# Gated attention and expert layer: causal masks in 64-row tiles, operand building a batch ahead, and normalising in pairs of units

## What was changed

The mask of a half unit's diagonal blocks was two products of 128 rows by 256 columns, one for each head's bank. It becomes four products of 64 rows by 128 columns; the mask of a 128x128 block is factored over 64 rows, and the two heads use the upper and the lower 64 rows, like the products that follow. q and k pieces stand in two buffers, one for each parity of the batch, and GpSimd builds a whole batch of k, then of q, during the batch before; batch 0's q is built on VectorE. GpSimd reads k straight from the context (the copy kin is gone) and copies the values. VectorE normalises two units (8 heads) at once, with the gate folded into the reciprocal, and GpSimd adds the residual. The bodies of the attention are unrolled by the program that builds them in place of a hardware loop over pairs. The masks come with a DMA load of their own.

```diff
+def diagonal_masks():
+    k, n, at = np.arange(ROWS)[:, None], np.arange(ROWS)[None, :], np.arange(P)[None, :]
+    last, first = k == ROWS - 1, k == 0
+    spread = [(at == k) & ~last,
+              ((at == k + ROWS) & ~last) | (last & (at < ROWS)),
+              ((at == k) & ~first) | (first & (at >= ROWS)),
+              (at == k + ROWS) & ~first]
+    edge = [np.where(last | (n > k), MASKED, 0.0), np.where(first | (k > n), MASKED, 0.0)]
+    half = np.concatenate([x.astype(np.float32) for x in spread + edge], axis=1)
+    return np.concatenate([half, half], axis=0).astype(np.float32)
...
-            def build_q(b, half):
-                if not isinstance(b, int) or b > 0:
-                    pool.wait_ge(t2_done, UPB * (b - 1) + 2 * half + 2).then_inc(pool_passed, 1)
+            def tiles(b):
+                return bass.ds(TPB * b, TPB)
+            def build_q(b, odd):
+                if not isinstance(b, int) or b > 1:
+                    pool.wait_ge(t2_done, UPB * (b - 1)).then_inc(pool_passed, 1)
                 pool.wait_ge(qhat_ready, b + 1).then_inc(pool_passed, 1)
-                parts(b, half, qhat, qrest, qcat, ((0, 1, 3), (3, 1, 2), 5), q_step, q_built)
-            def build_k(b, half):
-                if not isinstance(b, int) or b > 0:
-                    pool.wait_ge(t_done, UPB * (b - 1) + 2 * half + 2).then_inc(pool_passed, 1)
-                pool.wait_ge(kin_ready, b + 1).then_inc(pool_passed, 1)
-                parts(b, half, kin, krest, kcat, ((1, 2, 3), (2, 2, 2), 0), k_step, k_built)
+                parts(b, qhat[:, :, :].rearrange("p n (h d) -> p (n h) d", d=DH), qrest, qcat[:, odd, :, :, :],
+                      ((0, 1, 3), (3, 1, 2), 5), q_step, q_built)
+            def build_k(b, odd):
+                if not isinstance(b, int) or b > 1:
+                    pool.wait_ge(t_done, UPB * (b - 1)).then_inc(pool_passed, 1)
+                if isinstance(b, int) and b == 1:
+                    pool.wait_ge(cr_in, 16)
+                parts(b, cs[:, tiles(b), :].rearrange("p n (h d) -> p (n h) d", d=DH), krest, kcat[:, odd, :, :, :],
+                      ((1, 2, 3), (2, 2, 2), 0), k_step, k_built)
+            def make_v(b, odd):
+                if not isinstance(b, int) or b > 1:
+                    pool.wait_ge(av_done, UPB * (b - 1)).then_inc(pool_passed, 1)
+                g.tensor_scalar(vcat[:, odd, :, :, 0:DH].rearrange("p n h d -> p (n h) d"),
+                                cs[:, tiles(b), :].rearrange("p n (h d) -> p (n h) d", d=DH), 1.0, 1.0,
+                                ALU.mult, ALU.mult).then_inc(v_ready, 1)
...
+            def residual(b, pair):
+                m = 2 * b + pair
+                pool.wait_ge(o_read, m + 1)
+                columns = slice(pair * 2 * HPU * DH, (pair + 1) * 2 * HPU * DH)
+                rows = xs[:, tiles(b), columns].rearrange("p n (u c) -> p u n c", u=2)
+                g.tensor_tensor(rows, onorm[:, pair, :, :].rearrange("p (u n) c -> p u n c", u=2), rows,
+                                ALU.add).then_inc(x1_ready, 1)
             pool.wait_ge(half_set, 1)
+            pool.wait_ge(c0_in, 16)
+            pool.wait_ge(krows_set, 1)
             build_k(0, 0)
             power(0)
-            build_q(0, 0)
-            build_k(0, 1)
+            make_v(0, 0)
...
-            def body(b):
+            def body(b, odd):
                 for j in range(UPB):
-                    if j == 0 and exists(b):
-                        build_q(b, 1)
-                        if exists(b + 1):
-                            power(b + 1)
+                    if j == 0 and exists(b + 1):
+                        build_k(b + 1, 1 - odd)
+                        power(b + 1)
                     if j == 1 and exists(b + 1):
-                        build_k(b + 1, 0)
+                        build_q(b + 1, 1 - odd)
+                    if j % 2 == 1 and exists(b - 1):
+                        residual(b - 1, j // 2)
                     if j == 2 and exists(b + 1):
-                        build_q(b + 1, 0)
-                    if j == 3 and exists(b + 1):
-                        build_k(b + 1, 1)
-            batches(pool, body)
+                        make_v(b + 1, 1 - odd)
+            for b in range(B):
...
+                if group in (3, 4):
+                    residual(B - 1, group - 3)
...
+            def build_q0():
+                rows = qcat[:, 0, :, :, :].rearrange("p n h r -> p (n h) r")[:, :, 0:QK].rearrange(
+                    "p h (c d) -> p h c d", d=DH)
+                whole = qhat[:, :, :].rearrange("p n (h d) -> p (n h) d", d=DH)
+                dve.wait_ge(qhat_ready, 1)
+                v.tensor_copy(rows[:, :, 0:3, :], whole.unsqueeze(2).to_broadcast([P, TPB * H, 3, DH])).then_inc(q_step, 1)
+                dve.wait_ge(q_step, 1)
+                v.tensor_tensor(qrest[:, :, :], whole, rows[:, :, 0, :], ALU.subtract).then_inc(q_step, 1)
+                dve.wait_ge(q_step, 2)
+                v.tensor_copy(rows[:, :, 3:5, :], qrest[:, :, :].unsqueeze(2).to_broadcast(
+                    [P, TPB * H, 2, DH])).then_inc(q_step, 1)
+                dve.wait_ge(q_step, 3)
+                v.tensor_tensor(rows[:, :, 5, :], qrest[:, :, :], rows[:, :, 3, :], ALU.subtract).then_inc(q_built, 1)
...
-                    o = bank_ot[:, 0, 0:SEQ].rearrange("p (n h w) -> p n h w", n=TPB, w=QUAD)
+                    m = 2 * ob + oj // 2
+                    o = bank_ot[:, 0, :].rearrange("p (n h w) -> p n h w", n=2 * TPB, w=QUAD)
                     if exists(b):
                         maximum(b, j, 0)
-                    if j == 1 and exists(b + 1):
-                        variance(b + 1)
                     if exists(pb):
                         second_q(pb, pj)
                     if j == 0 and exists(b + 1):
-                        make_kin(b + 1)
                         tile_stats(b + 1, 0)
+                        tile_stats(b + 1, 1)
+                        merge_stats(b + 1)
+                        variance(b + 1)
                     if isinstance(b, int) and b == B - 1:
                         tile_stats_2(j)
-                    if j == 2 and exists(b + 1):
+                    if j == 1 and exists(b + 1):
                         make_qhat(b + 1)
-                    if j == 3 and exists(b):
-                        for half in range(HALVES):
-                            make_v(b, half)
                     if exists(b):
                         maximum(b, j, 1)
-                        row_hi, row_lo = shift_rows(j)
+                        row_hi, row_lo = shift_rows(j, odd)
                         merge_maxima(b, j)
                         dve.wait_ge(merge_done, UPB * b + j + 1)
                         v.tensor_copy(row_hi, maxima(j)).then_inc(chi_done, 1)
...
                         if j == 2:
                             softmax_end(0, 1, 1, 1)
                             add_bias(0, 1, 4)
-                    if exists(ob):
-                        dve.wait_ge(ot_done, on + 1)
+                    if exists(ob) and oj % 2:
+                        dve.wait_ge(ot_done, UPB * ob + oj + 1)
                         v.reciprocal(rsum[:, :, :], o[:, :, :, DH]).then_inc(recip_done, 1)
                     if exists(b):
                         dve.wait_ge(chi_done, UPB * b + j + 1)
                         v.tensor_tensor(row_lo, maxima(j), row_hi, ALU.subtract).then_inc(c_ready, 1)
-                    if exists(ob):
-                        dve.wait_ge(recip_done, on + 1)
-                        v.tensor_tensor(onorm[:, :, :].rearrange("p n (h d) -> p n h d", d=DH), o[:, :, :, 0:DH],
-                                        rsum[:, :, :].unsqueeze(3).to_broadcast([P, TPB, HPU, DH]),
+                    if exists(ob) and oj % 2:
+                        dve.wait_ge(recip_done, m + 1)
+                        v.tensor_scalar(rscaled[:, :, :], rsum[:, :, :], tg[:, 0:1], None, ALU.mult).then_inc(scale_done, 1)
+                        dve.wait_ge(scale_done, m + 1)
+                        wait(dve, x1_ready, m - 1)
+                        v.tensor_tensor(onorm[:, oj // 2, :, :].rearrange("p n (h d) -> p n h d", d=DH), o[:, :, :, 0:DH],
+                                        rscaled[:, :, :].unsqueeze(3).to_broadcast([P, 2 * TPB, HPU, DH]),
                                         ALU.mult).then_inc(o_read, 1)
-                    if j == 0 and exists(b + 1):
-                        tile_stats(b + 1, 1)
                     if isinstance(b, int) and b == B - 1:
                         merge_stats_2(j)
-                    if exists(ob):
-                        dve.wait_ge(o_read, on + 1)
-                        columns = slice(oj * HPU * DH, (oj + 1) * HPU * DH)
-                        v.scalar_tensor_tensor(xs[:, tiles(ob), columns], onorm[:, :, :], tg[:, 0:1],
-                                               xs[:, tiles(ob), columns], ALU.mult, ALU.add).then_inc(x1_ready, 1)
```

(142 more changed lines are left out.)

65 lines of the change are left out of this document (28 added, 37 removed).

## The program it belongs to

```python
x = x + jnp.tanh(g_xattn[0]) * _L0_xattn_ref(_layernorm(x, axis=-1), ctx_1024, ctx_1024)
x = x + jnp.tanh(g_ffn[0]) * _L0_ffn_ref(_layernorm(x, axis=-1), ...)
# _L0_xattn_ref
scores = jnp.einsum('bhtd,bhsd->bhts', qh, kh) / jnp.sqrt(jnp.float32(dh))
bias = make_alibi_bias(H, MAX_SEQ_LEN, RATIO)[:, -T:, -S:]   # -inf where s > t
attn = jax.nn.softmax(scores + bias[None], axis=-1)
out = jnp.einsum('bhts,bhsd->bhtd', attn, vh)
```

## Baseline

| what | value |
|---|---|
| median of 3 runs | 278.92 us (278.89 to 279.23) |
| the profiled execution's own time | 278.64 us |
| its span in the trace | 276.8 us, mean granted TensorE clock 0.985 |
| TensorE busy | 259.4 us (94%), 2520 matmuls |
| VectorE busy | 225.9 us (82%) |
| ScalarE busy | 162.0 us (59%) |
| GpSimd busy | 129.4 us (47%) |

### One profiled run, no edit

One profiled execution on the slowest core, in us unless ns is written; L12 is line 12 of the kernel. 1 busy time (PEld: TensorE's weight loads), 2 busy tenths in 40 slices (PEclk: granted clock), 3 DMA queues, 4 the chain that ended last, 5 costly groups with the idle time before them and its releaser, 6 DMA issues.

```text
span 276.8 us, 8282 instructions
## 1 busy us (share of the span) xinstructions
PE 259.4 (94%) x2520; PEld 173.8 (63%) x2520; DVE 225.9 (82%) x751; ACT 162.0 (59%) x303; POOL 129.4 (47%) x228
## 2 busy tenths in 40 slices
PE   8598999999999999999896989999999999999994
PEld 3243555555555555555443546889888897989892
DVE  4568889889898989989997789979797977879642
ACT  1123766866866776676963736465655554656552
POOL 1736335552553545345756531535354444445451
PEclk9989999999999999999997999999999999999998
DMA  6990000000000000000000000000000000000000
GB/s 189 268 210 2 5 0 4 2 4 0 0 0 0 0 0 0 0 0 0 2 0 2 1 2 0 1 4 20 2 20 1 19 0 19 0 19 10 9 21 19
DMA packets 12418, 5.92 MB, mean 21 GB/s; under 512 B 4506, under 2 KB 12269, under 8 KB 12397
## 3 DMA queue, kind: packets, MB, share of 16 engines
q1 hardware_dynamic: 12246, 5.48, 8.2%
q10 hardware_dynamic: 150, 0.17, 0.2%
HBM read 4.61 MB, written 1.05 MB: 20 GB/s over the span
## 4 chain that ended last, share of the span: by engine, by line
PE 56%; DVE 27%; issue 11%; ACT 2%; DVEq 2%; POOL 1%; POOLq 0%; ACTq 0%
PE bank_t L1012 6%; PE bank_s L1023 6%; PE bank_st L1051 5%; PE bank_av L1128 5%; PE bank_av L1069 5%; PE bank_st L1054 4%; PE bank_t L1040 4%; PE bank_s L1026 3%; DVE u L860 3%; PE bank_av L1244 3%; PE bank_ot L1083 3%; PE bank_s L1030 2%; DVE choice L696 2%; DVE negmax L534 2%; PE bank_av L1073 2%
## 5 line engine op out<-in xcount | busy, mean ns | idle before, releaser
L894 ACT ACTIVATE prob<-bank_st 128x768 f32<-128x768 f32 x64 | 52.0, 812 | 42.2 <-PE bank_st L1058 39.5
L465 POOL TENSOR_TENSOR hid<-u,spreadc 128x256 f32<-128x256 f32 x64 | 47.0, 738 | 60.6 <-DVE u L860 44.6
L534 DVE TENSOR_REDUCE negmax<-bank_s 128x6 f32<-128x768 f32 x64 | 61.0, 953 | 10.1 <-PE bank_s L1030 8.2
L1244 PE MATMUL bank_av<-hid,w 128*128 128x256 f32 x144 | 45.0, 395 | 0.8 <-POOL hid L465 0.2
L975 ACT ACTIVATE s<-bank_t,bcol 128x256 f32<-128x256 f32 x48 | 22.9, 478 | 31.3 <-PE bank_t L1224 31.3
L888 ACT COPY qkT<-bank_t 128x1024 bf16<-128x1024 bf16 x32 | 32.3, 1008 | 8.9 <-PE bank_t L1012 8.9
L860 DVE SCALAR_TENSOR_TENSOR u<-bank_t,bcol,s 128x256 f32<-128x256 f32 x48 | 23.1, 481 | 14.3 <-ACT s L975 14.1
L1222 PE MATMUL bank_t<-xTh,w13h 128*128 (+1 forms) x96 | 34.1, 355 | 0.3 <-ACT spreadc L989 0.2
L1224 PE MATMUL bank_t<-xTh,w13l 128*128 (+1 forms) x96 | 27.1, 282 | 0.0
L1223 PE MATMUL bank_t<-xTl,w13h 128*128 (+1 forms) x96 | 26.9, 280 | 0.0
L1023 PE MATMUL bank_s<-maskb,identb 128*128 128x256 bf16 x128 | 25.0, 277 | 0.6 <-DVE negmax L534 0.5
(11 more groups left out here) (154 smaller groups left out, 624.0 us busy)
## 6 DMA issues: line engine op xcount, KB each, us to landing
w<-We_in SPq DMA_DIRECT2D x3, 512.0 KB, 5.7
y_out<-outb SPq DMA_DIRECT2D x8, 128.0 KB, 1.8
xs<-x_in SPq DMA_DIRECT2D x1, 896.0 KB, 6.9
cs<-ctx_in SPq DMA_DIRECT2D x1, 896.0 KB, 9.4
spreadf<-spread_in SPq DMA_DIRECT2D x1, 512.0 KB
w<-ws_in SPq DMA_DIRECT2D x3, 64.0 KB, 4.1
cst<-table_in ACTq DMA_DIRECT2D x1, 169.0 KB, 3.0
xs<-x_in SPq DMA_DIRECT2D x1, 128.0 KB, 3.2
```

What stands on the lines that cost most here:

```text
L465: g.tensor_tensor(hid[:, slot, :], u[:, slot, :], spreadc[:, slot, :], ALU.mult).then_inc(hid_done, 1)
L534: v.tensor_reduce(negmax[:, j % 2, 2 * a:2 * a + 2, :], bank_s[:, :, 0:3 * P].rearrange("p h (n s) -> p h n s", s=P), AX_X, ALU.max, negat ...
L894: s.activation(prob[:, j % 2, 2 * a:2 * a + 2, :], bank_st[:, :, 0:3 * P], ACT.Exp).then_inc(exp_done, 1)
L1244: last = mm(ps_y, w2[:, k, :], hid[:, k % SLOTS, :], start=k == 0, stop=k == RCH, skip_group_check=True)
```

## Forecast, written ahead of the run

The prediction took TensorE to bound the steady attention, with VectorE next. From 278.9 us it took 13.5 off and added 2.5 for the later start and last residual, giving 267.9, stated as 267.5 us, range 261 to 273.5.

## Measured

Change in run time: +5.4%.

The changed kernel takes 293.78 us (median of 4 runs, 292.46 to 295.65) against 278.9 us before: a ratio of 1.054, with a 95% interval of 1.048 to 1.061. It is slower by about 15 us. The profiled execution took 292.46 us, with a span of 290.7 us; the span before was 276.8 us.

What follows compares the result with a forecast made beforehand.

Steps and rivals of the forecast that it cites:

- gain of 13.5 us in the steady attention: Steady attention: 64-row masks and less VectorE work save 0.5 us in each of 27 units, 13.5 us.
- price of 0.5 us for the end of the attention: End of the attention: the last residual goes through GpSimd ahead of the router, costing perhaps 0.5 us.
- What it would save on TensorE: Attention masks: heads' 64-row halves run side by side, 0.19 us less a group; after 0.2 us off, about 0.55 us a unit.
- I count 0.5 us for 27 units: Steady attention: saving counted for each unit after some coupling between the engines, 13.5 us in all.
- VectorE's busy time as the next limit: Steady attention: behind TensorE, VectorE limits next, its 3.7 us a unit falling to about 3.2 us.
- The later start of about 2 us: Kernel start: batch build of k and q, mask load and conversion, and buffer clear delay the first mask about 2 us.
- The strongest way to the other side: Every batch: GpSimd's longer chain makes VectorE wait for its layer norm, eating the gain; about 281 us, slower given 0.06.

## Review

### Why the prediction was wrong

It forecast 267.5 us, from 261 to 273.5, with 0.91 for faster; the kernel took 293.78 us. Two terms of its sum failed, and they have about equal parts in the miss of 26 us: a gain of 13.5 us in the steady attention, of which 0.5 us came, and a price of 0.5 us for the end of the attention, where 14.9 us were paid. The second is what made the kernel slower than before.

**The main cause is the end of the attention, which the prediction priced at "perhaps 0.5 us" and which cost 14.9 us.** GpSimd runs its program in order: the variance of the router's first group was ready at 134.17 us, and GpSimd took it up at 146.10 us, right behind the residual that stands ahead of it. The change put the residuals into that program, and with them waits for outputs that come four units behind the scores. The last residual in the attention's part of it stands in front of the router's layer norms, low parts of the expert weights included, and the last batch's two residuals stand between them. In the kernel before GpSimd had begun that work at 133.6 us, beside the last batch. The stretch from the last row maximum to the first choice of experts went from 24.54 to 39.48 us. With nothing changed but the order of GpSimd's program (router groups ahead of the residuals they don't need) the stretch was 24.51 us and the kernel took 281.4 us, 12.4 us less than as changed. It is not the whole 14.9 us, because the first low part of the weights, done beside the last batch again, holds VectorE there again: that batch takes 15.5 us up to its last maximum, in place of 12.9 us as changed and 15.6 us before, and one merge of the maxima, held for 2.19 us in place of 0.17, is 2.0 us of the difference. With the residual put back on VectorE the stretch was 24.06 us as well. The prediction looked at the cost of one residual, 0.5 us, and not at what stands behind its wait in the same queue. The low granted clock of TensorE in that stretch, 0.54 to 0.92, did not make it long by itself: with the order mended the clock was 1.00 again from 160 us on, and with the residual back on VectorE the stretch was short although the clock was 0.73 and 0.58 from 140 to 160 us. What the low clock added once the order had brought it about is not shown.

**The gain of 13.5 us in the steady attention did not come; it was 0.5 us in six batches (98.28 to 97.78 us).** What it would save on TensorE was read rightly: the two heads' 64-row halves run side by side, the masks of a half unit fell from 0.33 to 0.12 us, and TensorE's busy time fell from 20.00 to 17.37 us of 20, by estimate from 4.08 to 3.55 us a unit. The failed step is "I count 0.5 us for 27 units": it took the busiest engine's saving for the unit's, with VectorE's busy time as the next limit. What sets the unit is a loop of waits through both engines, and all that stands in it. The chain of waits of the changed kernel shows one pass, with hardly anything else in it:

```profile
73.72 0.40 PE bank_t L1083 x4
74.12 0.22 PE bank_st L1044 x4
74.34 0.11 PE bank_st L1095 x2
74.45 0.06 PE bank_st L1099 x2
74.51 0.55 PE bank_t L1057 x8
75.06 0.23 PE bank_ot L1125 x2
75.28 0.22 PE bank_s L1044 x4
75.50 0.06 PE bank_s L1069 x2
75.56 0.13 PE bank_s L1073 x2
...
75.71 0.97 DVE negmax L576
...
76.70 0.18 DVE negmax L583
...
76.91 0.20 DVE qcat L783
...
77.12 0.30 DVE qcat L794
...
77.48 0.23 PE bank_t L1083
```

TensorE's turn of the loop takes 2 us (second transposes of q, transposed scores, first transposes, outputs, scores), then VectorE's turn 1.7 us (maximum, merge, high and low part), and the next second transposes wait for that. A pass is 3.65 us at best (61.12 to 64.77 us), and VectorE's and TensorE's busy sums don't show it, since each engine has other work beside the loop. The bare loop would still have given 0.43 us a unit, by estimate 11.6 of the 13.5 us. But in three of a batch's four units VectorE takes longer in it. The statistics of the next batch, from 66.34 to 67.42 us, put off a maximum by about 0.6 us (an estimate, from the time at which the shortest pass starts its maximum), and GpSimd's operations held four of VectorE's small ones in the loop for 1.1 us in all. Four passes of 3.65 us and these 1.7 us make 16.3 us, and a batch took 16.4 us.

Only two of a unit's four masks lie in the loop. With the wide masks of before put back into the changed kernel (in a version with part of GpSimd's order mended, which took 288.6 us) it took 4.3 us more, 0.13 us a unit; alone on the kernel before, the narrow masks gave 3.2 us, 0.10 us a unit, and VectorE was then the limit, busy for 18.59 of 20 us.

**Most of what the loop had left, GpSimd's builds took.** A build of a whole batch has operations twice as wide, of 0.62 to 0.83 us in place of 0.40 to 0.51 us, and VectorE's merge and low part of the maxima, when they meet one, end 0.01 to 0.04 us behind its end: the merge took 0.58 us in place of 0.17 us. In a version of the changed kernel whose GpSimd program has the router's first three groups ahead of the residuals, a batch took 16.37 us and the kernel 288.6 us; with the builds cut to 1 of 32 heads and tiles, 15.28 us and 281.5 us. The mean merge and low part became shorter by 0.25 us together, and the unit by 0.27 us. That shows the price of the builds as a whole. With the narrow masks alone, where the builds are half as wide, a held operation took about 0.35 us, against 0.45 to 0.59 us in the changed kernel; halves of the same work in the new structure were not tried.

**The later start of about 2 us was sized about rightly.** The first mask came 1.54 us later and the first maximum 2.30 us later; 0.8 us of it is a clear of a buffer that had come ahead of the first mask. In the kernel with the mended order the first maximum was 3.3 us later than before, 1.0 us of it because two small copies of VectorE met GpSimd's builds and took 0.83 and 0.67 us in place of 0.20. That is more than the 2.5 us by which its span is still longer than before: what is left of the loss there is the start.

**The strongest way to the other side had the right engine and the wrong wait.** It was to be VectorE waiting for the layer norm behind GpSimd's longer chain, at 281 us. The trace has no such wait: VectorE makes the normalised q right behind its copy of the transposed q (70.11 and 70.44 us). GpSimd cost time through the lengths of its operations and through its order at the end.

### What to carry to other kernels

When work moves to another engine's in-order program, ask for each wait that moves along what stands behind it there, above all at the last pass, where the next stage's work is queued in the same program. An engine that is busy all the time may hide a loop through two engines that is only a little shorter: follow one pass of the chain of waits and add up its pieces, with what else its engines do within it in each unit, before the busiest engine's saving is counted. A change of many parts is better read by its parts: here the masks alone made the kernel 1.2% faster, while the whole made it 5.4% slower.

### What the runs showed of the hardware

Leaving or entering the 64-row mode costs TensorE about 0.1 us: from the second transposes to the mask behind them it was 0.23 us with 128-row masks (59.80 to 60.03 us) and is 0.33 us with 64-row masks (61.12 to 61.45 us), and from the last score product, which uses 64 rows, to the next mask it was 0.20 us when the mask used 128 rows (61.68 to 61.88 us) and is 0.11 us when it uses 64 (62.79 to 62.90 us). The Trainium skill, on the page "TensorEngine Tiling (Array Packing)", section "Key Properties", says that a change of tiling mode drains the engine; the trace agrees so far as each change costs that 0.1 us.

A GpSimd operation of 2.6 us (the low parts of the expert weights) held VectorE's merge of the row maxima, four numbers in a partition, for 1.98 us in the kernel before: GpSimd's ran from 135.80 to 138.43 us, VectorE's from 136.48 to 138.46 us, where 0.17 us is usual.
